# Gathered sums enter the banks first, TensorE adds the turned totals, and loads, splits and rings move

### What is the reference?

```python
h = relu(layernorm(x))
x = x + L0(h)          # 4 layers: h += relu(segment_sum(w * (LN(h) @ Wi)[src], dst) + bi); then h @ post_w + post_b
h = relu(layernorm(x))
x = x + segment_sum(masked(w * (h @ W_pruned.T)[src]), dst) + b      # W_pruned from the norms of h's columns
h = relu(layernorm(x))
h1 = relu(rgcn(h, basis1, comp1, loop_w1, bias1))  # msg = sum_b coef[b] * (h[src] @ basis[b]), 10 bases
h2 = relu(rgcn(h1, basis2, comp2, loop_w2, bias2)) # rgcn = segment_sum(msg * decay, dst) + bias + h @ loop_w
x = x + layernorm(h2 + h) * g + b
h = relu(layernorm(x))
e = relu(h[src] + h[dst] + edge_attr)
n = segment_sum(e, src) + segment_sum(e, dst) + (1 + eps) * h
x = x + relu(batchnorm(relu(batchnorm(n @ W1)) @ W2))
```

### Which lines change?

- `nodes_l0`: VectorE no longer adds the gathered sums G to the normalized rows Y. TensorE transposes Y into the bank and adds G's transpose by float32 matmuls against the identity. ScalarE squares a step's rows in one instruction instead of four. Weights and biases are loaded inside the pass.
- `nodes_l2`: one gathered table enters its bank first as transposes instead of as float32 matmuls after the product; the other is copied into its banks by ScalarE ("seed") and the products accumulate on it. Weights are loaded inside the pass; the transposed key loads leave it for `l3_edges`, where two plain loads and two transposes do their work.
- `carry_over` reads the head rows too and writes rows where it added them in memory. For the third network it also makes the float32r halves of the bases, whose rows are loaded during the passes before it.
- `sum_edges` has rings of 4 instead of 2. The first half of `nodes_l3` has rings of 4 for its rows and gathered sums; the sums from `dense` keep 2. Its weights are split later, in the small block behind it.

```diff
@@ carry_over @@
+                sp.dma_start(head[0:NC, :], ends[0]).then_inc(read, 16)
...
-                nc.vector.tensor_copy(more[0:NC, :], C.bank[0][0:NC, 0:D]).then_inc(copied, 1)
+                nc.vector.tensor_tensor(more[0:NC, :], C.bank[0][0:NC, 0:D], head[0:NC, :], ALU.add).then_inc(copied, 1)
+                for i, (whole, high, low) in enumerate(split):
+                    dve.wait_ge(rounded, i + 1)
+                    nc.vector.tensor_tensor(low, whole, high, ALU.subtract).then_inc(cut, 1)
+            @block.scalar
+            def _(act):
+                for (whole, high, low), here in zip(split, raw):
+                    act.wait_ge(*here)
+                    nc.scalar.activation(high, whole, ACT.Copy).then_inc(rounded, 1)
...
-                                             in_=more[0:NC, :], in_offset=None, compute_op=ALU.add).then_inc(added, 16)
+                                             in_=more[0:NC, :], in_offset=None).then_inc(put, 16)
@@ nodes_l0 @@
-        load_all(nc, C, "na", ...)
...
-                def add_total(s, r):
-                    dve.wait_ge(normed, s + 1)
-                    dve.wait_ge(got[r], landed(s, r, KT, ring=4))
-                    y = Y[:, r % 2, :, :]
-                    nc.vector.tensor_tensor(y, y, G[:, r, :, :], ALU.add).then_inc(added, 1)
...
-                    for k in range(KT):
-                        ...
-                        ins = nc.scalar.activation(SQ[:, par, k, :], H1[:, par, k, :], ACT.Square, ...)
+                    whole = KT - 1 if last_step(s, n) else KT
+                    ins = nc.scalar.activation(SQ[:, par, 0:whole, :], H1[:, par, 0:whole, :], ACT.Square)
...
                 def turn(s, r):
-                    pe.wait_ge(added, s + 1)
+                    pe.wait_ge(normed, s + 1)
...
-                    transpose_tiles(nc, C, 0, Y[:, r % 2, :, :]).then_inc(turned, 1)
+                    pe.wait_ge(got[r], landed(s, r, KT, ring=4))
+                    for h in range(2):
+                        for k in range(KT):
+                            nc.tensor.matmul(C.bank[h][:, k * P:(k + 1) * P], Y[:, r % 2, k, h * P:(h + 1) * P], C.ident[:, :],
+                                             is_transpose=True, start=k == 0, stop=False)
+                        for k in range(KT):
+                            ins = nc.tensor.matmul(C.bank[h][:, k * P:(k + 1) * P], G[:, r, k, h * P:(h + 1) * P], C.ident[:, :],
+                                                   start=False, stop=k == KT - 1)
+                    ins.then_inc(turned, 1)
@@ sum_edges: seg, res, stored, banks @@
-        seg = m.sb(f"{tag}_seg", [P, 2, KC, P])
+        seg = m.sb(f"{tag}_seg", [P, 4, KC, P])
@@ l2_edges @@
-            load_all(nc, C, tag, ...)
-            split_in_two(nc, Mem(nc, load), f"{tag}_B", ...)
@@ nodes_l2 @@
-        load_all(nc, C, "nd", ...)
...
-                for keys, row in ((C.skey, 0), (C.nkey, 1)):
-                    sp.dma_start(keys[:, :], rec_s[row:EP + row, R_SRC].rearrange("(c p) -> p c", p=P),
-                                 allow_slow_non_contiguous=True).then_inc(C.keyed, 16)
...
                     for q in range(2):
+                        for k in range(KT):
+                            nc.tensor.matmul(C.bank[2 + q][:, k * P:(k + 1) * P], G[:, s % RG, k, 1, q * P:(q + 1) * P], C.ident[:, :],
+                                             is_transpose=True, start=k == 0, stop=False)
                         for h in range(2):
-                            nc.tensor.matmul(C.bank[2 + q][:, :], W1[:, h, q * P:(q + 1) * P], eT[:, s % 2, h, :], start=h == 0, stop=False)
-                        for k in range(KT):
-                            ins = nc.tensor.matmul(C.bank[2 + q][:, k * P:(k + 1) * P], G[:, s % RG, k, 1, q * P:(q + 1) * P], C.ident[:, :],
-                                                   start=False, stop=k == KT - 1)
+                            ins = nc.tensor.matmul(C.bank[2 + q][:, :], W1[:, h, q * P:(q + 1) * P], eT[:, s % 2, h, :], start=False, stop=h == 1)
...
                     for k in range(KT):
                         out = C.bank[bank + k // 2][:, (k % 2) * D:(k % 2 + 1) * D]
-                        nc.tensor.matmul(out, C.ident[:, :], G[:, s % RG, k, 2, :], start=True, stop=False)
                         for h in range(2):
-                            ins = nc.tensor.matmul(out, xT[:, h, k * P:(k + 1) * P], W2[:, h, :], start=False, stop=h == 1)
+                            ins = nc.tensor.matmul(out, xT[:, h, k * P:(k + 1) * P], W2[:, h, :], start=False, stop=h == 1, skip_group_check=True)
...
+                def seed(s, r):
+                    ...
+                    act.wait_ge(got[s % RG], arrived(s, RG, KT))
+                    nc.scalar.activation(C.banks(4 + 2 * (s % 2), 2, KT), G[:, s % RG, :, 2, :], ACT.Copy).then_inc(seeded, 1)
@@ nodes_l3 @@
-            load_all(nc, C, "ne_second", ...)
-            split_in_two(nc, Mem(nc, load), "ne_W2", ...)
...
-            X3, S = mt.sb("ne_X3", [P, 2, KT, D]), mt.sb("ne_S", [P, 2, KT, D])
-            Gd = mt.sb("ne_Gd", [P, 2, KT, D])
+            X3, S = mt.sb("ne_X3", [P, 4, KT, D]), mt.sb("ne_S", [P, 2, KT, D])
+            Gd = mt.sb("ne_Gd", [P, 4, KT, D])
...
-                    run_steps(dve, n, [(1, lambda s, r: norm.finish(nc, dve, s, r)), (0, stats), (1, make)])
+                    run_steps(dve, n, [(1, lambda s, r: norm.finish(nc, dve, s, r % 2)), (2, make), (0, stats)], 4)
```

More of the change, by code:

```diff
@@ L416, in all_landed @@
 def all_landed(eng, sems, n, k=1):
-    for par in range(2):
-        last = n - 1 - (n - 1 - par) % 2
-        eng.wait_ge(sems[par], landed(last, par, k))
+    ring = len(sems)
+    for r in range(ring):
+        last = n - 1 - (n - 1 - r) % ring
+        eng.wait_ge(sems[r], landed(last, r, k, ring))
 def spread(row, k):
@@ L637, in _, with carry_over @@
                 nc.tensor.transpose(C.bank[4][0:NC + 1, P:2 * P], wsum[:, :], C.ident[:, :]).then_inc(wsummed, 1)
-def carry_over(nc, C, tag, k, table, bias, flat=None, fix=None):
+def carry_over(nc, C, tag, k, table, bias, flat=None, fix=None, split=(), raw=(), late=None):
     with ExitStack() as ctx:
         m = Mem(nc, ctx)
[L645 to L648, removed]
+        tail, head, more = (m.sb(f"{tag}_{x}", [P, D]) for x in ("tail", "head", "more"))
+        read, plain, summed, copied, zero, rounded, cut = (m.sem(f"{tag}_{x}") for x in (
+            "tail_read", "tail_plain", "carry_summed", "carry_copied", "zrow_put", "rounded", "cut"))
+        put = C.mem.sem(f"{tag}_carry_put")
+        ends = table[0:EP, :].rearrange("(c p) d -> p c d", p=P)
         with nc.Block() as block:
@@ L1054, in project_tiles, with nodes_l0 @@
     return ins
-def nodes_l0(nc, C, A, total, x1):
+def nodes_l0(nc, C, A, total, x1, biases):
     n = NODE_STEPS
@@ L1084, in load @@
                     sp.dma_start(X[:, r, :, :], rows(A["x"], s, KT)).then_inc(xread[r], 16)
+                    if first(s, 1):
+                        sp.dma_start(b[:, :], A["l0_pb"].broadcast_to([P, D])).then_inc(ready, 16)
+                        sp.dma_start(W[:, :, :], A["l0_pw"].rearrange("(h p) d -> p h d", p=P)).then_inc(ready, 16)
                 run_steps(sp, n, [(0, load), (4, lambda s, r: keep_x.put(sp, s, r, summed, x1, X1[:, r % 2, :, :]))], 4)
+                for j, name in enumerate(("l1_b", "l2_bias1", "l2_bias2")):
+                    sp.dma_start(biases[:, j, :], A[name].broadcast_to([P, D])).then_inc(later, 16)
                 keep_x.finish(sp)
+                sp.wait_ge(later, 48)
             @block.gpsimd
@@ L1252, in l1_edges, with _ @@
         with nc.Block() as block:
+            @block.sync
+            def _(sp):
+                early(sp)
             @block.gpsimd
@@ L1378, in weigh @@
                 def weigh(s, par):
-                    if not first(s, 2):
-                        act.wait_ge(summed, s + (-1))
+                    if not first(s, 4):
+                        act.wait_ge(summed, s + (-3))
                     for j in range(KC):
@@ L1390, in total @@
                     pe.wait_ge(segged, s + 1)
-                    if not first(s, 2):
-                        pe.wait_ge(evac, s + (-1))
+                    if not first(s, 4):
+                        pe.wait_ge(evac, s + (-3))
                     for j in range(KC):
@@ L1402, in evacuate @@
                     dve.wait_ge(summed, s + 1)
-                    if not first(s, 2):
-                        dve.wait_ge(stored[par], landed(s - 2, par))
+                    if not first(s, 4):
+                        dve.wait_ge(stored[par], landed(s - 4, par, ring=4))
                     nc.vector.tensor_tensor(res[:, par, :, :], C.bank[par][:, :].rearrange("p (j d) -> p j d", j=KC),
                                             spread(bias, KC), ALU.add).then_inc(evac, 1)
-                run_steps(dve, n, [(0, evacuate)])
+                run_steps(dve, n, [(0, evacuate)], 4)
```

(37 more changed lines are left out.)

193 lines of the change are left out of this document (119 added, 74 removed).

### What did one profiled run look like?

How to read it: one execution, slowest core, us unless ns; L and a number is a source line. 1 busy time by engine, 2 the same in 40 slices (tenths; PEclk the granted TensorE clock), 3 DMA queues, 4 the chain that set the end, 5 groups by cost and what they waited for, 6 DMA issues and landing times. The chain is left out here.

```text
span 4589.8 us, 64176 instructions
## 1 busy us (share of the span) xinstructions
PE 3590.0 (78%) x17336; PEld 2832.9 (62%) x17336; DVE 2785.4 (61%) x7597; ACT 1672.0 (36%) x3980; POOL 1991.9 (43%) x1837
## 2 busy tenths in 40 slices
PE   4959988878883899995999958999223547699985
PEld 3846666567752788884888846777111345578864
DVE  6767766577763676764666635887454345555553
ACT  1526433367772221210101104555342033355553
POOL 0523644477560555542444427774675534300000
PEclk6969999977797999997999979999555677899995
DMA  2824544466533222212111127664454666500019
GB/s 77 289 51 129 141 127 128 125 181 185 146 87 115 58 68 65 66 59 63 33 37 37 37 53 233 221 225 133 151 165 154 219 174 180 163 0 0 0 51 286
DMA packets 425784, 541.07 MB, mean 118 GB/s; under 512 B 72747, under 2 KB 367606, under 8 KB 425468
## 3 DMA queue, kind: packets, MB, share of 16 engines
q1 hardware_dynamic: 346077, 323.32, 21.9%
q0 software_dynamic: 79520, 215.56, 17.5%
HBM read 322.97 MB, written 215.73 MB: 117 GB/s over the span
## 5 line engine op out<-in xcount | busy, mean ns | idle before, releaser
L1648 DVE SCALAR_TENSOR_TENSOR l2e_M<-psum,coef,l2e_M 128x256 f32<-128x256 f32 x1332 | 581.1, 479 | 286.4 <-PE psum L1550 261.3
L1550 PE MATMUL psum<-l2e_Bhigh,l2e_gThigh 128*128 128x512 f32 x1480 | 581.3, 393 | 8.5 <-DVE l2e_M L1648 8.5
L1550 PE MATMUL psum<-l2e_Blow,l2e_gThigh 128*128 128x512 f32 x1480 | 578.1, 391 | 0.0
L1550 PE MATMUL psum<-l2e_Bhigh,l2e_gTlow 128*128 128x512 f32 x1480 | 577.5, 390 | 0.0
L1582 ACT ACTIVATE l2e_gThigh<-psum 128x512 fp32r<-128x512 f32 x74 | 44.2, 598 | 895.5 <-PE psum L1526 895.5
L1506 POOL TENSOR_TENSOR l2e_Mlow<-l2e_M,l2e_Mhigh 128x512 fp32r<-128x512 f32 x74 | 95.5, 1290 | 536.7 <-ACT l2e_Mhigh L1599 536.7
L967 PE MATMUL psum<-l_W,l_aggT 128*128 128x256 f32 x1184 | 324.6, 397 | 0.0
L1550 PEld LDWEIGHTS psum<-l2e_Bhigh,l2e_gThigh 128*128 128x128 f32 x1480 | 278.9, 188 | 67.1 <-DVE l2e_M L1648 11.1
L1550 PEld LDWEIGHTS psum<-l2e_Bhigh,l2e_gTlow 128*128 128x128 f32 x1480 | 278.5, 188 | 58.5
L1550 PEld LDWEIGHTS psum<-l2e_Blow,l2e_gThigh 128*128 128x128 f32 x1480 | 278.8, 188 | 55.7
L834 POOL DMA_INDIRECT l_G<-sums,sorted_rec x222 | 231.5, 1043 | 150.5 <-PE psum L954 103.3
(11 more groups left out here) (448 smaller groups left out, 9286.0 us busy)
## 6 DMA issues: line engine op xcount, KB each, us to landing
sums<-R SPq DMA_DIRECT2D x148, 256.0 KB
node_sums<-zero SPq DMA_DIRECT2D x1, 18944.0 KB
dense_sums<-zero SPq DMA_DIRECT2D x1, 18944.0 KB
na_X<-in_x SPq DMA_DIRECT2D x37, 512.0 KB, 5.2
x<-na_X SPq DMA_DIRECT2D x37, 512.0 KB, 3.6
node_sums<-l2e_res SPq DMA_DIRECT2D x74, 256.0 KB, 2.1
nd_X<-x SPq DMA_DIRECT2D x37, 512.0 KB, 3.6
x<-nd_X SPq DMA_DIRECT2D x37, 512.0 KB, 3.3
```

What stands on the lines that cost most here:

```text
L1550: ins = nc.tensor.matmul(C.bank[1 + (i + 2 * par) % 4][:, :], gT[x][:, par, 2 * j + h, :], B[y][:, h, 2 * p:2 * p + 2, :].rearrange("p b d ...
L1648: ins = nc.vector.scalar_tensor_tensor(out=out, in0=bank, scalar=c, in1=out, op0=ALU.mult, op1=ALU.add)
```

### How fast was the old version?

| | |
|---|---|
| time, median of 3 runs | 4591.83 us (4588.98 to 4594.52) |
| time of the profiled execution | 4591.46 us, its span 4589.8 us |
| PE busy | 3590.0 us, 78% |
| PE weight loads busy | 2832.9 us, 62% |
| DVE busy | 2785.4 us, 61% |
| ACT busy | 1672.0 us, 36% |
| POOL busy | 1991.9 us, 43% |
| `nodes_l0` | about 930 to 1262 us of the span |
| `l2_edges`, both layers | about 1485 to 2710 us |
| `nodes_l2` | about 2730 to 3225 us |
| first half of `nodes_l3` (gather, Gram sums) | about 3687 to 4011 us |

### Faster or slower?

The edit saved 4.7% of the run time.

The changed kernel takes 4373.86 us (median of 4 runs, 4372.89 to 4385.48), the kernel before 4593.18 us in the same session. The ratio is 0.9529, with a 95% interval of 0.9511 to 0.9547: 4.7% faster, 219 us. The forecast was 4345 us, in a range of 4270 to 4430 us. The profiled execution spans 4371.6 us, 218.2 us less than the 4589.8 us of before.

What follows compares the result with a forecast made beforehand. The prediction held that no engine bounds the whole span and summed by pass: 68 + 15 + 90 + 18 + 43 + 8 + 16 - 8 = 250 us off, about 4342 us, stated as 4345 us, 8 times in 10 between 4270 and 4430 us.

Steps and rivals of the forecast that it cites:

- Fourth network's node pass, first half: First half of `nodes_l3`: bound by a ring of two's round trip; with four, transfers bind at about 6 us a step, 90 us off.
- The weights: First half of `nodes_l3`: its weights split later, 18 us off.
- Third network's node pass: `nodes_l2`: TensorE falls from 10.8 to about 7.3 us a step, the step from 11.6 to 9.7 us, 68 us off.
- VectorE's 8.5 us a step, with its waits for ScalarE, ... then sets the pace: `nodes_l2`: once TensorE sheds work, VectorE and its waits for ScalarE, which gains a copy, set 9.7 us a step.
- The heads: Head of `nodes_l2`: 15 us more off from the loads there.
- First network's closing pass: `nodes_l0`: if the granted clock rises from 0.80, the pass loses 20 us, less 12 us of load blocks ahead of it.
- Bases, carries, edge sums: Loading bases early and splitting them inside the carry saves 43 us, the other carries 8 us, the deeper ring of `sum_edges` 16.
- The sum: Whole kernel: 68 + 15 + 90 + 18 + 43 + 8 + 16 - 8 = 250 us off.

### Why the prediction held in its sum and missed in its steps

**The main cause.** The kernel became 219 us faster mainly because passes that waited on a round trip or on a load of their own wait less. Besides, TensorE shed work in one node pass and ran at a higher granted clock in another. The largest piece is the first half of the fourth network's node pass, 68.7 us between its first and its last built tile. With its rings put back from four to two, in the old order, the kernel took 4442.9 us instead of 4373.9, so those 69 us are shown to come from there. The rest is 34.3 us in the third network's node pass, 35.5 us where the basis matrices are now loaded and split inside and ahead of the carries, 24.2 us in the edge sums with deeper rings, 21.5 us in the first network's closing pass, and heads of passes. Of these only the closing pass was taken apart by runs; the others are read from the two traces.

**Fourth network's node pass, first half: right in its mechanism, too large.** The forecast said that a ring of two bound it, that transfers would bind it next at 6 us a step, and that 90 us would go. It runs at 6.5 us a step and 68.7 us went. The DMA share rose from 0.66 to 0.89 between first and last build, with 230 GB/s. That transfers are now the limit fits this share, but no run took transfers away. VectorE's waits for the rows, with a ring of two in the kernel before and with four in the changed one, are:

```profile
  DMA ne_X<-x: 139.3, 37
...
  DMA ne_X<-x: 31.7, 15
  DMA ne_S<-dense_sums: 20.3, 11
```

The sums of the last line still have a ring of two. Whether they or the rows set the 6.5 us is open. The weights were to bring 18 us more; the pieces on both sides of the pass, which hold them and two cheaper carries, are 16.1 us shorter.

**Third network's node pass: the step that missed in size.** The forecast took 68 us for the pass, by 11.6 us a step falling to 9.7, and it got 34.3 us, 10.6 us a step. TensorE did shed its work, but less than forecast: between the first and the last build of `nd_V` it fell from 11.3 to 9.1 us a step, not by the 3.5 us from 10.8 to 7.3. The seeding matmuls went (2.5 us) and the transposes cost 1.2 us instead of 2.1, as forecast, but the granted clock fell from 1.00 to 0.95, and the mean of the output projection's matmuls rose from 379 to 426 ns. That did not set the time, as VectorE was busy for 97% of the stretch. The step that set it, and failed, is "VectorE's 8.5 us a step, with its waits for ScalarE, ... then sets the pace". VectorE set it, but at 10.3 busy us a step. The 8.5 was too low for the kernel before, as the stretch it was read from starts 49 us ahead of the first build of `nd_V`; from there on it is 9.1 us. And it grew by 1.2 us, though VectorE got no new work. A two-input instruction on 4 elements, with a median of 164 ns, is held while one or both of GpSimd's adds of 2.36 us run: its mean in the steady part of the pass was 1144 ns before and 1894 ns after.

```profile
L462 DVE SCALAR_TENSOR_TENSOR nd_n_bias<-nd_n_mv,nd_n_scale 128x4 f32<-128x4 f32 x60 | 68.7, 1144 | 2.0
```

This row stood in the trace of before, beside a shortest time of 161 ns, and the forecast did not use it. Replaced by four one-input instructions, VectorE's busy time fell by 78 us, and the kernel by 19.6 us more, to 4354.3 us. The pass then took 10.0 us a step in the mean, and in its steady part 10.4 us, the length of GpSimd's own row of adds and gathers with their issue gaps. So the 9.7 us were not reached without the hold either: by this trace GpSimd paces the pass then, and the forecast had not added GpSimd up.

The Trainium skill, on the page "SBUF — State Buffer", in its section on who interferes with whom, says that a VectorE instruction with two SBUF inputs contends with a GpSimd instruction that reads SBUF and is blocked until it ends. The trace agrees: the small instruction was held over two GpSimd adds in a row, 5.14 us. The Trainium skill's page "GPSIMD Engine Reference", section "Specifications", names two SBUF inputs as one of two conditions, and the run in which that instruction had only one tensor input had no hold.

**The heads: half true.** The forecast gave 15 us for the loads at the head of the third network's node pass. The head shrank, by 18.5 us with its carry. But the key loads that left it were moved, not removed: the fourth network's edge pass has its first normalized rows 18.2 us later after the node pass's end. VectorE idles there until the records land:

```profile
3098.29 0.27 DVE L1953 CAST l_key_lines<-l_recs_here 74x128 f32<-74x128 int32 x1 [23.10 <-DMA l_recs_following<-rec_s]
```

With the keys loaded early again the kernel took 4378.7 us, no clear difference. The node pass's first `nd_V` came 13.4 us later, and VectorE's first work on the edge pass's rows 13.6 us earlier after that pass (ScalarE's 17.7 us): an exchange. The forecast had not read where the moved load would be waited for. Two loads of 296 KB each, issued at 3078.86 and 3079.18 us, had landed only at 3098.3 us. Four loads of 256 KB issued right behind them had a median of 19.1 us to landing, against 3.8 us for all loads of that kind, so the stretch was slow for others too. The Trainium skill, on the page "DMA: Bandwidth & Descriptors", in its section on why a DMA increments its semaphore by 16, says that the largest number up to 16 that divides the slowest dimension of both sides sets how many DMA engines share a transfer. These have 74 partitions, so an estimate by that rule is 2 engines. No run here shows it, as none changed their shape.

**First network's closing pass: wrong sign.** The forecast was a loss of 20 us, because eight more float32 matmuls a step cost 2.1 us on an engine with about 1.1 us idle. The pass became 21.5 us shorter. The cost was as forecast: 67.6 us over 32 steps, 2.1 us. What failed is the loss that the forecast put beside a rising clock. The clock rose to 0.99, and TensorE's old work became cheaper with it: its busy time went from 7.2 us of 8.3 to only 7.6 us of 7.7, so 1.8 of the 2.1 us were given back (an estimate from these busy times), and the idle 1.1 us a step shrank to 0.1. The same projection matmuls took 478 ns in the mean before and 384 ns after:

```profile
L1052 PE MATMUL psum<-na_W,na_yT 128*128 128x256 f32 x536 | 166.3, 478 | 32.3 <-ACT na_yT L1153 32.3
...
L1077 PE MATMUL psum<-na_W,na_yT 128*128 128x256 f32 x519 | 120.2, 384 | 0.0
...
L1197 PE MATMUL psum<-ident,na_G 128*128 128x128 f32 x512 | 67.6, 275 | 0.0
```

These rows also show the wait for ScalarE's copy (`na_yT`) ahead of the projection go from 32.3 us to nothing. The forecast priced the new work at full clock but set it against an idle time read at the clock of before. The excess of 1.0 us a step would be 36 us; its 20 us grant the clock some return, for which it has no sum, and too little. Two runs show the cause. With VectorE adding again, TensorE's matmuls taken away, the clock was 0.82, the pass 290.4 us and the kernel 4391.8 us. With VectorE adding and TensorE doing those eight matmuls for nothing, the clock was 0.99, the pass 276.6 us and the kernel 4380.0 us. So 13.6 us of the 21.5 come with TensorE's addition, useless matmuls in its place bring as much (13.8 us), and at that clock VectorE's relief was worth nothing. The other 7.9 us belong to the one-instruction squares and the loads, which were not told apart.

The Trainium skill, on the page "TensorE: Matmul & The Clock Gate", section "Part 1: The HAM clock gate", states that the engine's default is the throttled state and that activity releases it. The two runs agree: 257 busy us of TensorE in 290 went with 0.82, 272 in 276 with 0.99.

**Bases, carries, edge sums: right in kind.** The forecast had 43, 8 and 16 us. The two pieces with the bases gave 35.5 us, and `sum_edges` 24.2 us, so one was too large and one too small. In `sum_edges` VectorE's wait for stored sums, before and after, is

```profile
  DMA node_sums<-l1s_res: 29.5, 34
...
  DMA node_sums<-l1s_res: 3.6, 8
```

**The sum.** 250 us were forecast and 219 measured. That the two lie so close is partly luck: 42 us too little in the closing pass stood against 34 and 21 us too much in the two other node passes, and 14 to 18 us for the moved keys, which had no term.

### What carries over to other kernels?

Where a pass has a granted clock well under 1, price the whole of TensorE's work at the clock that the change will leave, not only the new matmuls: here 2.1 us a step more of them, even useless ones, made the step 0.4 us shorter. Where a short instruction's mean is far over its median, look at what the engine beside it does in that time before counting on the time freed elsewhere. Read an engine's time per step between the same instructions of the first and the last step, not from a stretch that takes in the head of the pass. And add up every engine with its issue gaps, for the next limit is not always the second busiest. A load that a change takes out of one head has to be followed to where it is waited for.

### What did the hardware show that was not expected?

- Useless matmuls shortened a pass: 290.4 us at a clock of 0.82 without them, 276.6 us at 0.99 with them.
- A VectorE instruction of 0.16 us with two inputs lasted 5.14 us, across two GpSimd adds that followed each other within 0.1 us. When it began inside the first add it lasted 2.1 us (14 times of 14 between 2720 and 3030 us); when it began while a gather was being issued, 0.4 us ahead of that add, it lasted over both (14 of 14). With one input a form of it took 206 ns in the mean beside the same adds.
- With that instruction replaced, GpSimd's third gather of a step took 1.75 us instead of 0.96 (at 2887.08 us), while VectorE ran the two big adds, from 2886.80 us on. In the changed kernel the same is seen in every second step, in which the gather begins 0.3 us after those adds do; where they begin 0.7 us into it, it takes 0.94 us. No run took the adds away, so this cause is argued and not shown.
